# Scores by 32-row tiles straight from the packed operand, instead of whole-array products against a block-diagonal copy

**Profiler page.** The page is one execution under the profiler, slowest core; times in us unless marked ns, Lnnn a source line. Parts: engine busy times, 40 slices in busy tenths (PEclk is TensorE's granted clock), DMA queues, the critical chain, the costliest instruction groups (busy, mean ns, idle before and its releaser), DMA issues. The chain is left out here.

```text
span 437.0 us, 9426 instructions
## 1 busy us (share of the span) xinstructions
PE 303.0 (69%) x2752; PEld 202.8 (46%) x2752; DVE 278.4 (64%) x786; ACT 210.0 (48%) x497; POOL 200.0 (46%) x402
## 2 busy tenths in 40 slices
PE   0245778988897776677667776786876877775871
PEld 0122344555554444455445554564655545553551
DVE  5952445676774447557566766697976667555654
ACT  0220354454543345355454545467766667554450
POOL 9442333443533334445475666665444324222243
PEclk9999999999998889889898988899999999989796
DMA  4245465645445333344433453355556556554200
GB/s 144 67 144 146 124 163 141 172 108 141 121 128 126 93 89 82 93 119 118 113 90 102 107 137 88 89 137 128 149 126 159 150 127 159 142 144 109 62 21 24
DMA packets 40065, 51.14 MB, mean 117 GB/s; under 512 B 6448, under 2 KB 33456, under 8 KB 40016
## 3 DMA queue, kind: packets, MB, share of 16 engines
q1 hardware_dynamic: 40016, 50.55, 44.7%
HBM read 3.61 MB, written 1.05 MB: 11 GB/s over the span
## 5 line engine op out<-in xcount | busy, mean ns | idle before, releaser
L553 DVE TENSOR_REDUCE negmax<-score_ps 128x8 f32<-128x1024 f32 x96 | 117.2, 1221 | 118.5 <-PE score_ps L303 61.1
L434 ACT ACTIVATE probs<-attend_ps 128x1024 f32<-128x1024 f32 x96 | 98.4, 1025 | 42.2 <-PE attend_ps L336 29.9
L303 PE MATMUL score_ps<-spread,packed 128*128 128x512 f32 x192 | 83.0, 508 | 27.7 <-DMA spread<-packed 25.8
L333 PE MATMUL attend_ps<-spread,packed 128*128 128x512 f32 x192 | 80.1, 492 | 0.8 <-ACT probs L434 0.8
L743 POOL TENSOR_TENSOR len_inverse<-length,minus_one 16x1 f32<-16x1 f32 x32 | 19.0, 594 | 100.1 <-DVE junk L573 100.1
L352 PE MATMUL xo_bank<-probs,v_aug 128*32 128x128 f32 x1536 | 59.6, 303 | 0.7 <-ACT probs L434 0.7
L303 PEld LDWEIGHTS score_ps<-spread,packed 128*128 128x128 f32 x192 | 38.4, 209 | 42.8 <-DMA spread<-packed 35.2
L352 PEld LDWEIGHTS xo_bank<-probs,v_aug 128*32 128x32 f32 x1536 | 44.1, 120 | 19.8 <-issue 16.2
L443 ACT COPY o_sb<-xo_bank 128x256 f32<-128x256 f32 x48 | 17.9, 373 | 67.3 <-PE xo_bank L352 67.3
L735 POOL TENSOR_TENSOR strip<-exact,strip 128x256 fp32r<-128x256 f32 x48 | 35.7, 743 | 23.5 <-ACT strip L484 18.1
L319 PE MATMUL small_bank<-ident_r,negmax_parts 128*32 128x128 f32 x48 | 11.2, 233 | 40.0 <-DVE negmax_parts L565 34.3
(11 more groups left out here) (97 smaller groups left out, 605.2 us busy)
## 6 DMA issues: line engine op xcount, KB each, us to landing
spread<-packed SPq DMA_DIRECT2D x192, 128.0 KB, 2.4
packed<-strip SPq DMA_DIRECT2D x144, 128.0 KB, 2.1
out_dram<-y_out SPq DMA_DIRECT2D x16, 64.0 KB, 2.0
x_in<-x_dram SPq DMA_DIRECT2D x2, 384.0 KB, 4.7
spread<-negmax_T SPq DMA_DIRECT2D x48, 16.0 KB
ctx<-ctx_dram SPq DMA_DIRECT2D x2, 384.0 KB, 4.7
rows_sb<-rows_dram SPq DMA_DIRECT2D x1, 704.0 KB, 4.8
packed<-spare_rows SPq DMA_DIRECT2D x5, 128.0 KB, 2.6
```

Of the source, the lines that this page charges most:

```text
L303: last = nc.tensor.matmul(score_ps[:, half, :], packed[:, slot, q, 0, :], spread[:, slot, :, q, 1, :], start=True, stop=l != SELF)
L333: last = nc.tensor.matmul(attend_ps[:, half, :], packed[:, slot, q, 1, :], spread[:, slot, :, q, 0, :], start=True, stop=l != SELF)
L434: nc.scalar.activation(probs[:, u % 2, 2 * pair:2 * pair + 2, :].rearrange("p a s -> p (a s)"), attend_ps[:, :, :].rearrange("p a s -> p ( ...
L553: nc.vector.tensor_reduce(negmax[:, :].rearrange("p (j q) -> p q j", q=QUADS)[:, 2 * pair:2 * pair + 2, :], score_ps[:, :, :].rearrange("p ...
```

**Starting point.**

- median of 3 runs: 440.86 us (437.56 to 443.87)
- the profiled execution, time / span: 438.83 us / 437.0 us
- busy share of the span: PE, DVE, ACT, POOL: 69%, 64%, 48%, 46%
- mean DMA moved: 117 GB/s, of 51.14 MB in all
- TensorE's mean granted clock: 0.937
- largest waits of engines, total: DVE for scores 118.5 us; PE for the copied operand 25.8 us; PE for the masked context 29.6 us

**Task.**

```python
Q = einsum('bsd,hdk->bhsk', x, Wq) * m        # m: 0 for rows of x that are all zero
K = einsum('bsd,hdk->bhsk', kv, Wk) * m
V = einsum('bsd,hdk->bhsk', kv, Wv) * m
energy  = einsum('bhsk,bhtk->bhst', Q, K)
lengths = sum(energy[:, :, 0, :] != 0, axis=-1)        # per head, from the first query row
energy  = where(cols >= lengths, -inf, energy)         # self and cross
out     = softmax(energy / sqrt(8)) @ V * m
x1 = layernorm(x + self(x));  x2 = layernorm(x1 + cross(x1, context))
x3 = layernorm(x2 + fc2(relu(fc1(x2))))
y  = layernorm(x3 + Wo(outer(x3, context)))            # no length mask, biases on q, k, v
```

**Patch.**

- `spread` and `put_spread` are gone. `score` and `attend` call `heads`, which issues eight products per pair: each takes 32 partitions of `packed` as stationary (32x128) and moving (32x128) operand, and alternates between two row tiles that write the two PSUM banks. Self units start each bank with the causal product (`causal`).
- `transpose_negmax` moves from the end of step n (unit n+2) to the middle of step n+1, behind the first score call; ScalarE's `evacuate_negmax` and SP's `put_negmax` move with it. The latter now leads SP's step.
- The length mask is made by one GpSimd operation (`invert_length`) and one ScalarE operation (`length_rows_of`), and `put_spare` (64 KB) writes all changing spare rows.
- `strip` has four parts instead of six, so `round_high` writes half as much; two of the three `put_packed` transfers now have 512-byte pieces instead of 1 KB.
- x and the context come in a second, transposed copy from the host: self fronts need no transpose, outer fronts one instead of two.
- Row masks for the cross layer are made for four sequences at a time in the self stage (`row_masks1`), `masked_context` runs one step earlier into a ring of three, and the masked fc2 bias of each sequence is made in the self stage (`masked_bias`).
- The set-up has no memsets of `spread`; loads stand in another order, and the operand ring grows from 5 to 6.

```diff
+            def causal(dst, future):
+                for half in range(2):
+                    nc.tensor.matmul(dst[:, half, :], ident_b[:, :],
+                                     future[:, :].unsqueeze(1).broadcast_to([128, QUADS, S]), start=True, stop=False)
+
+            def heads(dst, n, pair, stationary, moving):
+                alone = layer_of(n) != SELF
+                for q in range(QUADS):
+                    for half in range(2):
+                        at = slice(64 * pair + 32 * half, 64 * pair + 32 * half + 32)
+                        last = nc.tensor.matmul(dst[:, half, q * S:(q + 1) * S], packed[at, n % RING, q, stationary, :],
+                                                packed[at, n % RING, q, moving, :], start=alone,
+                                                stop=alone or q == QUADS - 1)
+                return last
...
-                for half in range(2):
-                    q = 2 * pair + half
-                    last = nc.tensor.matmul(score_ps[:, half, :], packed[:, slot, q, 0, :], spread[:, slot, :, q, 1, :],
-                                            start=True, stop=l != SELF)
-                    if l == SELF:
-                        last = nc.tensor.matmul(score_ps[:, half, :], ident_b[:, :],
-                                                future_s[:, :].unsqueeze(1).broadcast_to([128, BLOCKS, S]),
-                                                start=False, stop=True)
-                last.then_inc(scored.sem, 1)
+                if layer_of(a) == SELF:
+                    causal(score_ps, future_s)
+                heads(score_ps, a, pair, 0, 1).then_inc(scored.sem, 1)
...
                 front_transpose(n + FRONT)
                 attend(n, 0)
                 score(n + SCORE, 0)
+                transpose_negmax(n + 1)
                 values(n + VALUES)
...
                 tail(n + TAIL, 1)
-                transpose_negmax(n + SCORE)
                 tail(n + TAIL, 2)
...
-                for kind in range(2):
-                    dst = strip[:, f % 2, 3 * kind:3 * kind + 3:2, :]
-                    src = qk_ps[:, kind, :].unsqueeze(1).broadcast_to([128, 2, S])
...
+                    last = nc.scalar.copy(strip[:, f % 2, 0:4:2, :], qk_ps)
...
+            def row_masks1(v):
+                if not exists(v) or layer_of(v) != SELF or sequence_of(v) % MASK_CHUNK != MASK_CHUNK - 1:
+                    return
+                end = sequence_of(v) + 1
+                first = end - MASK_CHUNK
+                dve.wait_ge(x1_ready.sem, x1_ready(v))
+                nc.vector.tensor_reduce(most1[:, first:end], x1[:, first:end, :], AX_X, ALU.max,
+                                        apply_absolute_value=True).then_inc(mask1_chain, 1)
...
-                for t in range(TERMS):
-                    sp.dma_start(packed[t:128:4, slot, :, :, :].rearrange("p q e s -> p q (e s)").bitcast(F32),
-                                 strip[:, f % 2, 2 * t:2 * t + 2, :].rearrange("p e s -> p (e s)").bitcast(F32)
+                for t, (q_part, step) in enumerate(((0, 3), (0, 2), (1, 1))):
+                    sp.dma_start(packed[t:128:4, slot, :, :, :].bitcast(F32),
+                                 strip[:, f % 2, q_part:q_part + step + 1:step, :].bitcast(F32)
...
             def step(n):
-                put_spread(n + FRONT - 2)
+                put_negmax(n + 1)
                 store(n + LAST - 1)
-                put_length(n + FRONT - 1)
-                put_negmax(n + SCORE)
+                put_spare(n + FRONT - 1)
                 put_packed(n + FRONT)
```

More of the change, by code:

```diff
@@ L19 @@
 BIG = 1.0e30
+FAR = 1.0e20
 EPS = 1e-5
@@ L80, in __call__, with xattn_kernel @@
         return (self.before[n] + (own if k is None else min(k, own))) * self.step
-def xattn_kernel(nc, x, ctx_in, weights, rows, qk_bias, fc1_bias, out):
+def xattn_kernel(nc, x, x_T, ctx_in, ctx_in_T, weights, rows, qk_bias, fc1_bias, out):
     with ExitStack() as stack:
@@ L330, in attend @@
                     pe.wait_ge(exp_done.sem, exp_done(u, 1))
-                for half in range(2):
-                    q = 2 * pair + half
-                    last = nc.tensor.matmul(attend_ps[:, half, :], packed[:, slot, q, 1, :], spread[:, slot, :, q, 0, :],
-                                            start=True, stop=l != SELF)
-                    if l == SELF:
-                        last = nc.tensor.matmul(attend_ps[:, half, :], ident_b[:, :],
-                                                future_t[:, :].unsqueeze(1).broadcast_to([128, BLOCKS, S]),
-                                                start=False, stop=True)
-                last.then_inc(attended.sem, 1)
+                if layer_of(u) == SELF:
+                    causal(attend_ps, future_t)
+                heads(attend_ps, u, pair, 1, 0).then_inc(attended.sem, 1)
             def values(v):
@@ L420, in evacuate_x_T @@
             def evacuate_x_T(f):
-                if not exists(f):
+                if not exists(f) or layer_of(f) == SELF:
                     return
```

322 lines of the change are left out of this document (167 added, 155 removed).

**Estimate beforehand.** Self steps were taken as bound by TensorE, cross steps by the row-mask loop, outer steps by a loop of transfers. Start 42 + 68.8 + 44 + 68 + 107 + drain 36 = 365.8 us, scaled to 369; range 338 to 420.

**After the run.** The edit saved 13.2% of the run time.

The changed kernel takes 389.66 us (median of four executions, 381.46 to 399.9) against 442.37 us before on the same chip. The ratio, here and further down, is that of the fast executions of both kernels: 0.868, with a 95% interval of 0.852 to 0.884. The forecast was 369 us, the range 338 to 420.

What follows compares the result with a forecast made beforehand.

Steps and rivals of the forecast that it cites:

- signs of being wrong: Profile: narrow products 0.1 us or more apart; TensorE awaiting maxima's transfer; half clock at tiles; first score after 25 us.
- c: Time of one call of eight narrow products on TensorE, four calls a unit; taken as 0.56 us, as much as before.
- rival 3: Narrow products: tiles load one after the other, c = 0.90; 416 us, chance 0.14.
- rival 2: Narrow products: a load waits for its own tile's product, c = 0.77; 395 us, chance 0.12.
- rival 1: Narrow products: loads hide fully and tiles overlap, c = 0.32; 341 us, chance 0.10.
- rival 6: Narrow products: loads and products of tiles overlap with nothing, c = 1.32; slower, 487 us, chance 0.08.
- Switches: TensorE's loss between whole-array and tiled work: 0.13 us each, eight more in a self step, four elsewhere; bounds 0 to 0.28.
- Steps at full clock: Forecast step times: self 7.64 us, no gain; cross 6.8, TensorE and VectorE alternating; outer 6.28, a loop of transfers.
- The 3%: Added to step sums because the self step's real mean is 7.60 us where one step reads 7.38.
- rival 4: Maxima reach TensorE late: if their landing doubles to 4.9 us, 8.0 us bounds every step; about 418 us, chance 0.07.
- Start and drain: First output at 42 us instead of 61.4 (bounds 38 and 50); drain 36 instead of 40.9 (bounds 33 and 41).
- rival 5: TensorE's clock falls because 32-row products count for less than whole-array ones in cross and outer steps; 440 us, chance 0.07.

Runs made afterwards that it cites:

- the last experiment: Changed kernel plus maxima from ScalarE's queue, whole-array products in cross-step hidden-layer waits and early waits, weight rows loaded before x: 345.3 us median of six.

**Why the prediction was right or wrong.**

Right: faster, in the range, and in the main for the reasons given. TensorE never waits for the masked context, the block-diagonal transfers are gone, and at full clock, in the last experiment, every stage but the drain is shorter than forecast. The median is 21 us above the forecast, and the profiled execution 32 us above the sum made for one. That the miss is no larger is in part luck, since two errors work against each other: the last experiment's span is 22 us below the sum (343.4 against 365.8, with other edits in it too), and the changed kernel, with its waits and its clock, is 54 us above that. The fastest execution of the last experiment, 336.9 us, lies below the range. Two of the four signs of being wrong were seen: waits for the maxima's transfer ahead of the attention, and half clock where the tiles run.

*c.* 0.56 forecast, 0.50 measured: the size was right, the picture behind it half. Whole-array products take 0.93 us a call, the upper bound of the forecast, and tiles about half of it; but not because two tiles run side by side, since four products of one tile in a row go at the same pace. With that rival 3 (0.90) is out. So is rival 2: products of one row tile follow each other at 0.0625 us, where a load that waits for its own tile's product would give 0.165 by the prediction's estimate. The Trainium skill (TensorE: Matmul & The Clock Gate, The mechanism) has the load overlap only when the row group differs; here it made no difference, and the measurement decides. Rivals 1 and 6 are out by the same number.

*Switches.* 0.13 us forecast; a call takes 0.60 us in front of whole-array work (the run with one product a call) and 0.50 in front of another call, so 0.1. The upper bound of 0.28 is 0.26 by its own rows (1.11 less 0.85). The drain at a change of the tiling mode, which the Trainium skill states (TensorEngine Tiling (Array Packing), Key Properties), agrees with this.

*Steps at full clock.* Self 6.94 (forecast 7.64), cross 6.15 (6.8), outer 5.75 (6.28), from the last experiment: the forecasts are 9 to 11% too dear. The 3% added to each step, c and the switches explain the self step: 7.42 less 4 x 0.06 for the calls and 8 x 0.03 for the switches is 6.94. In the cross step the same gives 6.41 - 0.24 - 0.12 = 6.05 for TensorE; VectorE, for which the forecast had 6.44 of work, is busy for 5.9 us a step (58.85 us in ten). In the stretch of the outer chain shown, the strip issues took 1 us more than forecast and the landing 0.6 us less.

*Prices of rivals.* Two do not follow from their own terms: rival 1 comes out at 344 to 346 us instead of 341, and rival 6 at about 481 instead of 487. Which rivals the range holds stays the same.

*The maxima, rival 4.* Their landing did not double: 1.84 us in the outer chain, 2.80 at 180 us. Its mechanism came about in small: 12.5 us of waits.

*Start and drain.* 42 forecast (at most 50), 50.7 measured: the mis-sized term of the early part. The first exact copy came at 14.1 instead of 11.1, since two x loads held SP for 3.56 us ahead of the weight rows; and TensorE ran at the low clock throughout. With the clock up the start is 39.8. The drain was 36 (at most 41) and took 44.1 us at a clock of 0.58, and 41.7 at 0.57 in the last experiment. How much of this is clock no run shows.

*The clock, rival 5.* This is the step that failed: the sum has no term for a lower clock, since the prediction had low stretches "few now, behind the 2.16 us idle gaps, and these go", and it gave 0.07 to a clock that falls because 32-row products count for less. Those gaps went, but the wait for the maxima made others, and with the tiles the clock stayed down for up to 58 us where the kernel before was back in a few; in other runs it fell with no wait above 0.75 us near. It did not take all of rival 5's price, since at full clock the same work can hold it: 112 us at 1.00 from 241.4 us on. In the profiled execution the five cross steps at the lower level alone lost 5 x (10.8 - 6.2) = 23 us. That the tiles are the cause is shown by the two fillings in the same places, one of whole-array and one of 32-row products, with the waits alike, and borne out by the heads over the whole array. What ends a low stretch, why the order of the tiles matters, and how much filling is enough stay open.

**What to carry to other kernels.**

Where a change puts small tiles in place of whole-array products, ask of TensorE's clock two things and not one: what takes it down, a long wait or, as in three of the falls above, no more than the short waits of every step; and whether the work behind the fall can bring it up again. Here the cheap remedy was both: take the transfer that TensorE waits for off the queue where it stands behind others, and put whole-array products into waits that exist anyway; in front of every call they cost more than they gave. Compare executions by the granted clock before reading a difference of a few per cent into an edit.

**What was not expected of the hardware.**

Eight products with 32 stationary rows and 128 columns take 0.50 us at full clock, in either order of their tiles, and eight over the whole array 0.93. TensorE was busy for 132.2 of 133.1 us and stayed at the lower level for all of them. And the recorded clock is no guide at the very start: it reads 1.00 from the first row, while the projections of the changed kernel at 9 us take 0.63 us, as at the lower level, and 0.39 at full clock. So the mean clocks given here leave out the start, and so does the 0.94 of the kernel before, whose projections take 0.63 us until 31 us.
